# New order of the calls behind the fiftieth attention step in a four-layer kernel

**Trace summary.** How to read it: one execution, slowest core, us unless ns; L and a number is a source line. 1 busy time by engine, 2 the same in 40 slices (tenths; PEclk the granted TensorE clock), 3 DMA queues, 4 the chain that set the end, 5 groups by cost and what they waited for, 6 DMA issues and landing times.

```text
span 845.9 us, 19016 instructions
## 1 busy us (share of the span) xinstructions
PE 705.9 (83%) x5912; PEld 518.1 (61%) x5980; DVE 755.6 (89%) x1782; ACT 699.6 (83%) x2207; POOL 530.5 (63%) x954
## 2 busy tenths in 40 slices
PE   2774796886616799999999999999998878889997
PEld 2333474555303577777777777777776656656665
DVE  4799888998886999999999999999999799997654
ACT  2563798999985999999999999999998877765542
POOL 4713452455308999889899898898976557456200
PEclk9986898998959999999999999999999999999999
DMA  9512000002090264535355446354543525630001
GB/s 246 187 50 100 1 1 1 2 1 100 16 183 11 53 99 85 93 73 97 76 91 86 81 87 94 75 91 82 89 76 62 95 47 110 107 69 26 1 26 51
DMA packets 175684, 61.74 MB, mean 73 GB/s; under 512 B 155616, under 2 KB 173280, under 8 KB 175328
## 3 DMA queue, kind: packets, MB, share of 16 engines
q1 hardware_dynamic: 172656, 57.78, 34.1%
q10 hardware_dynamic: 2928, 2.75, 1.2%
HBM read 16.46 MB, written 2.10 MB: 22 GB/s over the span
## 4 chain that ended last, share of the span: by engine, by line
DVE 38%; PE 12%; ACT 10%; issue 6%; POOL 3%; DMA 0%; POOLq 0%; DVEq 0%; SPq 0%; ACTq 0%
DVE c_parts L2845 8%; DVE c_smax L2827 8%; DVE c_rs L2794 4%; PE c_p_s L2084 4%; ACT c_p_s L2296 3%; DVE err L222 3%; DVE vf_lo L2863 3%; DVE c_rc L2789 3%; DVE c_qT_lo L2818 3%; PE c_p_y L2100 2%; PE c_p_o L2100 2%; ACT c_parts L2309 2%; ACT c_junk L2271 2%; DVE off L187 1%; PE c_p_q L1950 1%
## 5 line engine op out<-in xcount | busy, mean ns | idle before, releaser
L2296 ACT ACTIVATE c_p_s<-c_p_s,c_nbias,c_qrms 128x192 f32<-128x192 f32 (+1 forms) x256 | 166.9, 768 | 12.8 <-POOL c_nbias L2618 12.7
L2309 ACT ACTIVATE c_parts<-c_p_s,c_rinv 128x192 bf16<-128x192 f32 (+1 forms) x256 | 131.6, 690 | 4.6 <-DVE c_rinv L2836 4.3
L2845 DVE SCALAR_TENSOR_TENSOR c_parts<-c_p_s,c_rinv,c_parts 128x192 bf16<-128x192 f32 (+1 forms) x256 | 110.8, 477 | 4.0 <-ACT c_parts L2309 3.9
L2296 ACT ACTIVATION_READ_ACCUMULATOR c_p_s<-c_p_s,c_nbias,c_qrms 128x1 f32 x256 | 107.0, 435 | 0.0
L1998 PE MATMUL c_p_s<-c_kT,c_qT_hi 128*128 128x128 bf16 (+1 forms) x512 | 102.0, 250 | 0.0
L2827 DVE TENSOR_REDUCE c_smax<-c_p_s 128x1 f32<-128x192 f32 (+1 forms) x256 | 95.4, 416 | 2.3 <-PE c_p_s L1998 2.1
L2271 ACT ACTIVATE c_junk<-c_p_q 128x128 bf16<-128x128 f32 x256 | 81.5, 502 | 10.6 <-PE c_p_q L1950 10.6
L2553 POOL TENSOR_TENSOR c_rot<-c_rc,c_rs 128x512 f32<-128x512 f32 x64 | 82.0, 1282 | 6.2 <-DVE c_rs L2794 3.5
L2570 POOL TENSOR_TENSOR c_rms<-c_mean,neghalf 128x5 f32<-128x5 f32 x64 | 75.6, 1181 | 0.7
L2271 ACT ACTIVATION_READ_ACCUMULATOR c_junk<-c_p_q 128x1 f32 x256 | 74.3, 433 | 0.0
L2045 PE MATMUL c_p_y<-wo_hi,vf_hi 128*128 128x256 bf16 x256 | 69.8, 273 | 3.9 <-DVE vf_lo L2863 3.0
(11 more groups left out here) (260 smaller groups left out, 2832.2 us busy)
## 6 DMA issues: line engine op xcount, KB each, us to landing
X<-in_x ACTq DMA_DIRECT2D x4, 512.0 KB, 11.4
vc<-in_wq SPq DMA_DIRECT2D x1, 2048.0 KB, 7.5
vc<-in_wo SPq DMA_DIRECT2D x1, 2048.0 KB, 7.9
vc<-a_zero SPq DMA_DIRECT2D x2, 1024.0 KB, 9.2
c_pT<-c_parts SPq DMA_TRANSPOSE x128, 3.3
out<-X SPq DMA_DIRECT2D x8, 256.0 KB, 2.5
vc<-in_up SPq DMA_DIRECT2D x2, 512.0 KB, 8.8
vc<-in_down SPq DMA_DIRECT2D x2, 512.0 KB, 12.6
```

The source lines that it names most:

```text
L2296: last = nc.scalar.activation(s, s, ACT.Exp, bias=nbias[:, n % 4, t:t + 1], scale=qrms[:, 2 * j + i, t:t + 1], accum_out=rsum[:, n % 4, t: ...
L2309: last = nc.scalar.activation(parts[:, j % 2, i, at], p_s[n % 3][:, at], ACT.Copy, scale=rinv[:, n % 4, t:t + 1])
L2845: last = nc.vector.scalar_tensor_tensor(parts[:, j % 2, i, ALL + OFF[t]:ALL + OFF[t] + ROW[t]], p_s[n % 3][:, at], rinv[:, n % 4, t:t + 1] ...
```

**Old kernel.**

| what | before |
| --- | --- |
| time, median of 3 runs (lowest to highest) | 849.64 us (847.38 to 850.88) |
| the profiled execution's own time | 848.03 us |
| its span | 845.9 us |
| mean granted TensorE clock | 0.946 |
| busy share TensorE / VectorE / ScalarE / GpSimd | 83% / 89% / 83% / 63% |
| granted clock, 590 to 640 us | 1.00 |
| granted clock, 640 to 660, 660 to 680, 680 to 700, 700 to 720 us | 0.98, 0.93, 0.91, 0.91 |
| granted clock, 720 to 820 us | 1.00 |

**Task.**

```python
# third layer: 16 heads of 128, 4 key heads, causal over the own rows
q = rms_norm(layernorm(x) @ wq); k = rms_norm(layernorm(x) @ wk); v = layernorm(x) @ wv
q, k = rope(q), rope(k)
k_full = concat(rms_norm(ctx @ wk_ctx), k); v_full = concat(ctx @ wv_ctx, v)
x = x + softmax(q @ k_full.T * scale + mask) @ v_full @ wo
# fourth layer: for each block of 64 weights the best of 16 scales by squared error
for s in SHRINKS:
    scale = base * s
    deq = clip(round(wb / scale), -15, 15) * scale
    err = sum((deq - wb) ** 2)
    best_scale = where(err < best_err, scale, best_scale)
h = maximum(layernorm(x) @ deq(w_fc).T, 0)
x = x + (h * h) @ deq(w_proj).T
```

**Modification.** The call lists of TensorE, ScalarE, GpSimd and VectorE behind the loop are put in a new order. The same operations run on the same engines. The trials from the fifty-third on take the three buffers of `off` in another order, the number that a trial's total has in its semaphore is worked out anew, and the choice of which trials are early and late moves into the helpers. One wait is added ahead of square(1, 0) on VectorE. A cut of the diff:

```diff
@@ -138,7 +138,7 @@
 
 
 
-    LAST, RINGS = 52, 55
+    LAST, RINGS, LATER = 52, 55, 2
 
     def __init__(self, nc, sb, sem, name, first, ahead):
         super().__init__(nc, sb, sem, name, first)
@@ -151,13 +151,13 @@
             if not late:
                 self.made_at[n] = made + 1
             self.near_of[n] = n % 4 if n >= self.RINGS else 2 + n // 2 % 2 if late else made % 2
-            self.off_of[n] = n % 3 if n >= self.RINGS else 1 + n // 2 % 2 if late else 0
+            self.off_of[n] = (0, 2, 1)[n % 3] if n > self.LAST else 1 + n // 2 % 2 if late else 0
             for table, before in ((self.near_of, self.near_before), (self.off_of, self.off_before)):
                 before[n] = max((m for m in range(n) if table[m] == table[n]), default=None)
         self.total_at = {}
         for s in range(-ahead, units):
-            for n in (s + ahead - 1, s + ahead - 3):
-                if 0 <= n < units and self.is_late(n) == (n == s + ahead - 3):
+            for n, late in ((s + ahead - self.LATER, True), (s + ahead, False)):
+                if 0 <= n < units and self.is_late(n) == late:
                     self.total_at[n] = len(self.total_at) + 1
 
     def is_late(self, n):
...
@@ -2111,96 +2111,96 @@
                 project_q(s + 8)
                 score(s + 4, 1)
             project_kv(57)
+            turn_q(56)
             finish(49)
-            finish(50)
             project_q(58)
             score(54, 0)
-            score(54, 1)
+            finish(50)
             values(51)
             project_q(59)
             project_kv(58)
-            turn_q(56)
+            score(54, 1)
+            values(52)
             score(55, 0)
-            score(55, 1)
-            project_kv(59)
-            values(52)
-            finish(51)
-            project_kv(60)
-            values(53)
-            finish(52)
             turn_q(57)
             project_q(60)
+            project_kv(59)
+            finish(51)
...
@@ -2208,50 +2208,50 @@
             z_turn(1, 1)
             down(0, 7)
             up(1, 0)
+            z_turn(2, 0)
             up(1, 1)
-            z_turn(2, 0)
             up(1, 2)
+            z_turn(2, 1)
             up(1, 3)
-            z_turn(2, 1)
             up(1, 4)
             up(1, 5)
-            up(1, 6)
             down(1, 0)
             z_turn(3, 0)
             down(1, 1)
+            up(1, 6)
             down(1, 2)
             down(1, 3)
+            up(1, 7)
             down(1, 4)
             down(1, 5)
-            up(1, 7)
+            z_turn(3, 1)
             up(2, 0)
-            up(2, 1)
-            z_turn(3, 1)
-            up(2, 2)
-            up(2, 3)
-            up(2, 4)
-            up(2, 5)
...
@@ -2619,16 +2620,15 @@
                                         ).then_inc(bias_done, 1)
 
             @within
-            def find_shrink(n):
-                find.late_shrink(pool, n // find.UNITS, n % find.UNITS)
-
-            @within
             def find_late(n):
-                find.late_distance(pool, n // find.UNITS, n % find.UNITS)
+                if find.is_late(n):
+                    find.late_shrink(pool, n // find.UNITS, n % find.UNITS)
+                    find.late_distance(pool, n // find.UNITS, n % find.UNITS)
 
             @within
             def find_late_square(n):
-                find.late_square(pool, n // find.UNITS, n % find.UNITS)
+                if find.is_late(n):
+                    find.late_square(pool, n // find.UNITS, n % find.UNITS)
 
             def deviation(i):
                 pool.wait_ge(norm_stat, 2 * i + 2)
...
@@ -2676,88 +2673,88 @@
             turned_k(55)
             roots(55)
             rotate_q(56)
+            biases(53, 0)
+            means(56)
+            scales(55)
+            roots(56)
+            scales(56)
             normed_k(55)
             high_k(55)
+            rest_k(55)
             turned_k(56)
-            biases(53, 0)
-            scales(55)
-            means(56)
-            roots(56)
+            biases(53, 1)
             normed_k(56)
             high_k(56)
-            scales(56)
-            rest_k(55)
+            rotate_q(57)
+            means(57)
+            turned_k(57)
             rest_k(56)
-            deviation(0)
-            rotate_q(57)
-            turned_k(57)
-            means(57)
-            biases(53, 1)
             roots(57)
-            biases(54, 0)
             normed_k(57)
             high_k(57)
             scales(57)
             rest_k(57)
+            rotate_q(58)
+            biases(54, 0)
+            deviation(0)
             biases(54, 1)
-            rotate_q(58)
...
@@ -2964,6 +2968,8 @@
             def square(i, k):
                 n = FK * i + k
                 dve.wait_ge(rect_done, n + 1)
+                if n == FK:
+                    dve.wait_ge(sq_done, FK)
                 part(dve, g_lo, n - 1)
                 nc.vector.tensor_tensor(sq[:, n % 2], rect[:, n % 2], rect[:, n % 2], ALU.mult).then_inc(sq_done, 1)
 
@@ -2988,232 +2994,229 @@
                 maxima(s + 4, 0)
                 inverses(s + 3, 1)
                 add(s - 1)
-                if not find.is_late(s - 1 + EARLY):
-                    find_total(s - 1 + EARLY)
-                if find.is_late(s - 3 + EARLY):
-                    find_total(s - 3 + EARLY)
+                find_total(s - 1 + EARLY)
+                find_late_total(s - 3 + EARLY)
                 rests(s + 3, 0)
                 turn_q(s + 6)
                 rests(s + 3, 1)
-                if not find.is_late(s + EARLY):
-                    find_distance(s + EARLY)
+                find_distance(s + EARLY)
                 maxima(s + 4, 1)
+            rope_q(57)
+            values(50)
+            rope_k(57)
+            find_total(57)
+            inverses(53, 0)
+            inverses(53, 1)
             stat(0)
-            values(50)
-            rope_q(57)
-            inverses(53, 0)
-            rope_k(57)
+            rope_q(58)
+            maxima(54, 0)
             rests(53, 0)
-            maxima(54, 0)
-            rope_q(58)
-            find_total(57)
-            inverses(53, 1)
+            rests(53, 1)
+            values(51)
+            turn_q(56)
...
-            maxima(56, 0)
-            find_total(63)
-            maxima(56, 1)
             maxima(57, 0)
-            inverses(56, 0)
-            choose_least()
-            choose_equal()
-            rests(56, 0)
-            inverses(56, 1)
-            turn_q(58)
-            rope_q(61)
-            rests(56, 1)
-            turn_q(59)
             maxima(57, 1)
-            inverses(57, 0)
+            rope_k(61)
+            turn_q(60)
             values(55)
             maxima(58, 0)
-            rope_k(61)
+            find_total(62)
+            inverses(57, 0)
+            inverses(57, 1)
+            rope_k(62)
+            find_total(63)
+            inverses(58, 0)
+            choose_least()
             rests(57, 0)
-            inverses(57, 1)
-            rope_q(62)
-            inverses(58, 0)
-            choose_far()
             rests(57, 1)
             rests(58, 0)
-            rope_k(62)
-            turn_q(60)
             maxima(58, 1)
             maxima(59, 0)
+            choose_equal()
             values(56)
-            choose_shrink()
             maxima(59, 1)
             inverses(58, 1)
...
```

More of the change, by code:

```diff
@@ L2121, in _ @@
             project_kv(58)
-            turn_q(56)
+            score(54, 1)
+            values(52)
             score(55, 0)
-            score(55, 1)
-            project_kv(59)
-            values(52)
-            finish(51)
-            project_kv(60)
-            values(53)
-            finish(52)
             turn_q(57)
             project_q(60)
+            project_kv(59)
+            finish(51)
+            score(55, 1)
+            turn_q(58)
+            finish(52)
+            score(56, 0)
+            values(53)
+            project_q(61)
+            score(56, 1)
+            project_kv(60)
             values(54)
+            turn_q(59)
             finish(53)
-            project_q(61)
+            project_q(62)
+            turn_q(60)
+            project_kv(61)
             finish(54)
-            score(56, 0)
-            score(56, 1)
+            values(55)
             score(57, 0)
-            values(55)
-            project_kv(61)
-            turn_q(58)
             score(57, 1)
-            turn_q(59)
-            project_q(62)
+            project_q(63)
             score(58, 0)
-            turn_q(60)
+            project_kv(62)
+            turn_q(61)
+            values(56)
             finish(55)
-            project_kv(62)
-            values(56)
-            project_q(63)
+            project_kv(63)
             score(58, 1)
@@ L2176, in _ @@
             score(62, 1)
+            finish(60)
             score(63, 0)
+            score(63, 1)
+            w_turn(2)
             values(61)
-            w_turn(2)
```

(334 more changed lines are left out.)

130 lines of the change are left out of this document (52 added, 78 removed).

**Effect.** Run time stayed within half a per cent, down by 0.46%.

The changed kernel takes 845.64 us (median of six runs, 845.02 to 847.27) beside 850.29 us for the kernel before in the same comparison (847.38 to 850.88). The ratio is 0.9954, with a 95% interval of 0.9936 to 0.9972: faster by about half a per cent. The profiled execution took 845.02 us, its span is 843.0 us and the mean granted clock 0.938. It is the shortest of its six, and the profiled execution before was also a short one, 848.03 us: so the two traces differ by 3.0 us and not by the 4.65 us of the medians.

The account below looks back on a forecast made before the run. VectorE was taken to bound 650 to 760 us, TensorE the rest; 3.7 us for the gap plus 2 us for mixing less 1 us of new waits, taken as 4.5 us, gave 849.64 - 4.5 = 845.1 us, range 838 to 853.

Parts of the forecast that it names:

- A wait of VectorE of 3.7 us, just behind the loop: VectorE's remainders wait 3.67 us for ScalarE at 658.40 us; the new order should remove this nearly whole, about 3.7 us.
- The gap is there because deviation(0): On GpSimd deviation(0), with a 1.02 us power, runs ahead of biases(53, 1), which starts only at 656.21 us; exponentials wait.
- Finer mixing of scores and projections: In the tail, a third of VectorE's other 5.6 us of idle time was estimated to come back, 2 us.
- new waits: Waits that the new order of the tail brings, booked as a loss of about 1 us.
- the busy times stay: No operation added or dropped in the tail, so busy sums stay; only idle time can be won, 9.28 us of VectorE.
- The new feed-forward order gives nothing: Feed-forward matmuls at the end start some 4.5 us earlier; their own changed order gives nothing.
- The slower way: Later choices delay dequantization and weight turns, TensorE's ups lack weights, two new gaps: about 853 us; slower by over 0.5%: 0.20.

**Why the prediction was right, and where its steps were not.**

The predicted time was 845 us (838 to 853) and the measured one is 845.64 us, 4.65 us under the kernel before. The main cause of the gain is one call: GpSimd's biases(53, 1) no longer stands behind rotate_q(57), the rotation of the queries of step 57. With that call alone moved in the old kernel, the ratio was 0.9954 (0.9941 to 0.9967), which is the ratio of the whole change; by the medians it is 3.45 us.

- **A wait of VectorE of 3.7 us, just behind the loop, lies on the path, and its removal counts nearly whole: right.** VectorE, which bounds the stretch from 650 to 760 us, waited 3.67 us there in the kernel before. With the bias moved alone the wait was 0.32 us and the median 3.45 us lower. With the old order put back at this place in the changed kernel, VectorE waited 3.06 us and the time rose to 848.46 us.
- **The gap is there because deviation(0), with its power of 1.02 us, runs ahead of the bias: wrong.** With the deviation alone moved behind the biases the time was 850.23 us beside 849.83 us (ratio 1.0004, 0.9992 to 1.0017) and the gap again 3.67 us. GpSimd then stood idle for 2.41 us at rotate_q(57). That call needs VectorE's rope_q(57), which comes behind stat(0) and values(50) and ends about 3.5 us after the maxima that the bias needs. In the kernel before the power ended at 653.96 us and rope_q(57) at about 654.1 us: two waits that ended at almost the same time, of which the chain of waits showed one. What can be left of the predicted cause is stat(0) as VectorE's first call, which delays rope_q(57) and with it the rotation. The Trainium skill, page PSUM — Partial Sum Buffer, section Engine vs sequencer instructions, states the rule: "ScalarE/VectorE/GpSimdE queues are strict FIFO." The trace agrees: the bias, whose maxima were done at about 651.9 us, started at 657.57 us, behind the rotation.
- **Finer mixing of scores and projections gives 2 us, new waits cost 1 us: not borne out.** The mixing gained nothing to be measured. Without the 3.67 us gap VectorE's idle time in its part of the tail was 9.28 - 3.67 = 5.61 us before and is 5.39 us after. Old gaps went, and new ones of 3.86 us between 705 and 729 us came in their place. The moved bias and the new feed-forward order put into the old kernel, without the rest, gave a ratio of 0.9949 (0.9937 to 0.9961), not to be told from the whole change. A net gain or loss of 1 us lies within the intervals.
- **No operation is added, so the busy times stay: wrong for VectorE.** From the loop's last maxima to the end it was busy for 154.78 us after 153.47 us. Four rounding instructions of the dequantization ran beside GpSimd's work and took 0.90 to 1.38 us in place of about 0.42 us, where in the kernel before one did. This cost of the new order was not in the sum. That the overlap is its cause is read from the traces and was not tried by itself.
- **The new feed-forward order gives nothing: probably too low.** Put into the old kernel alone it gave a ratio of 0.9988 (0.9976 to 0.9999), about 1.15 us by the medians. The stretch from the first to the last finished group shrank from 65.40 to 64.60 us with it alone, and to 64.50 us with the whole change. Some 0.64 us of that is a wait of TensorE for GpSimd's normed rows that fell away. TensorE was busy for 64.71 of 65.40 us there, and the prediction took that for full.
- **That the sum came so close is luck.** Predicted were 3.7 + 2 - 1 + 0 = 4.7 us, taken as about 4.5 us. The pieces measured alone are 3.45 and 1.15 us by the medians, 4.6 us together, and 4.20 us when put in at once. By these medians the net 1 us that was booked for the mixing lay in the feed-forward part, and two errors cancel; the intervals are too wide to settle a term of 1 us.
- **The slower way, later choices that leave ups without weights, did not come.** The first up started at 739.0 us after 741.8 us before, and TensorE's timeline shows no wait from 760 to 830 us. A late choice may have held up TensorE once: it waited 4.39 us from 697.6 us on for the transposes of step 57, whose parts VectorE made behind choose_least. With choose_least moved behind three rests it waited 4.02 us for vf_lo in their place, and the time, 845.19 us, was not to be told from the change's.

What stays open: whether putting rope_q(57) ahead of stat(0) on VectorE, with GpSimd's old order, would have closed the gap too; what the longer roundings cost in time; and whether moving choose_least gains the 1 us or so that the times can't show. The first two were not tried.

**What to carry to other kernels.**

Before a gap is put down to the call that the chain of waits shows, read what else stands in that engine's queue ahead of the late call, and when each of those would have been released: a second wait that ends at nearly the same time keeps the gap as it is. In a long reordering, look for the single call that stands behind something it does not need; here one moved line of some 280 brought about three quarters of the gain by the medians, 3.45 of 4.65 us. An engine that is 99% busy may still hold a last part of a gain, if it bounds its stretch to the end; here it was about 0.9 us in the traces. And compare busy times as well as waits after a reordering: the same instruction took 0.42 us or 1.38 us here, depending, as far as these traces show, on what ran beside it.

**What the runs showed of the hardware.**

Behind a long wait of TensorE the granted clock was lower. In the changed kernel TensorE was idle for 4.39 us up to 701.97 us. The windows around it, with the columns of the profile's windows (the last but two is the granted clock):

```profile
690.00:700.00 10.00, 6.12 (x72) 4.93 (x70) 10.00 (x24) 8.50 (x35) 8.28 (x17) 1.00 0.29 56
700.00:710.00 10.00, 8.04 (x53) 6.21 (x54) 7.78 (x20) 5.35 (x15) 2.13 (x7) 0.66 0.60 91
710.00:720.00 10.00, 8.48 (x90) 6.65 (x87) 9.90 (x22) 6.61 (x19) 1.85 (x4) 1.00 0.53 138
```

Matmuls of 512 columns start 0.43 us apart right behind the wait, where the granted clock is 0.50 (from 702 to 707 us), the lower level of 1.2 GHz, and 0.22 us apart at 2.4 GHz later, at 715.27 us. Not every wait is followed by this: in the kernel before TensorE was idle for 2.21 us up to 749.70 us, and the granted clock stayed at 1.00 from 740 to 760 us. In the changed kernel the lower clock fell into a stretch that VectorE bounds, and no run shows that it cost time.
